# Scaling the nodes' own rows on GpSimd beside the fetch of the target values

**Profile.** One profiled execution on the slowest core, in us unless ns is written; L12 is line 12 of the kernel. 1 busy time (PEld: TensorE's weight loads), 2 busy tenths in 40 slices (PEclk: granted clock), 3 DMA queues, 4 the chain that ended last, 5 costly groups with the idle time before them and its releaser, 6 DMA issues. The chain is left out here.

```text
span 2808.9 us, 33100 instructions
## 1 busy us (share of the span) xinstructions
PE 2235.1 (80%) x7361; PEld 1112.2 (40%) x7362; DVE 2032.1 (72%) x4001; ACT 1478.9 (53%) x3808; POOL 1439.8 (51%) x1266
## 2 busy tenths in 40 slices
PE   1987647899996997849888963996599945699988
PEld 1744436644442443323333421332334314344445
DVE  6898875276666617966776992556599969799976
ACT  0137864488881004536653533663366635688854
POOL 0000000277771568987776996774377720577700
PEclk9979988999998999979999986998699975799999
DMA  2000040300003112338773335775111231577710
GB/s 103 23 1 1 1 152 10 106 3 3 3 3 138 32 33 66 127 134 276 209 260 94 134 138 187 211 211 139 14 46 44 47 121 53 159 208 204 199 42 26
DMA packets 128566, 278.03 MB, mean 99 GB/s; under 512 B 33761, under 2 KB 36598, under 8 KB 128442
## 3 DMA queue, kind: packets, MB, share of 16 engines
q0 software_dynamic: 62480, 150.74, 20.4%
q1 hardware_dynamic: 65962, 125.83, 12.5%
HBM read 208.77 MB, written 67.34 MB: 98 GB/s over the span
## 5 line engine op out<-in xcount | busy, mean ns | idle before, releaser
L1647 PE MATMUL ps<-rows,stage 128*128 128x512 f32 x704 | 350.4, 619 | 135.0 <-DMA rows<-rel_table,ix_src 122.0
L157 POOL DMA_INDIRECT recA<-rec_blk,pos_blk x170 | 417.9, 2459 | 72.6 <-issue 41.5
L1580 POOL DMA_INDIRECT rows<-rel_table,ix_src x352 | 344.1, 978 | 120.8 <-PE ps L1647 55.0
L1629 DVE TENSOR_TENSOR region<-region,ps 128x512 f32 x352 | 241.9, 687 | 135.1 <-PE ps L1647 105.4
L1483 POOL DMA_INDIRECT rows<-xt_table,ib x208 | 201.3, 968 | 206.9 <-ACT ib L1451 143.0
L2107 PE MATMUL ps<-region,own 128*128 128x512 f32 x640 | 284.4, 604 | 0.0
L1972 PE MATMUL ps<-region,rows 128*128 128x512 f32 x640 | 276.3, 593 | 0.0
L157 POOL DMA_INDIRECT recC<-rec_blk,pos_blk x170 | 226.2, 1331 | 72.6 <-issue 42.5
L1647 PEld LDWEIGHTS ps<-rows,stage 128*128 128x128 f32 x704 | 119.1, 192 | 363.1 <-issue 239.9
L1356 DVE TENSOR_REDUCE rows<-ps 128x8 f32<-128x1024 f32 x208 | 241.9, 1219 | 23.5 <-PE ps L1409 20.2
L1460 ACT ACTIVATE stage<-rows,region 128x64 f32<-128x64 f32 x832 | 220.4, 336 | 45.0 <-DMA rows<-xt_table,ib 32.4
(11 more groups left out here) (368 smaller groups left out, 4212.1 us busy)
## 6 DMA issues: line engine op xcount, KB each, us to landing
rel_table<-region SPq DMA_DIRECT2D x20, 1024.0 KB, 4.4
rel_table<-rows SPq DMA_DIRECT2D x20, 1024.0 KB, 4.0
xt_table<-stage SPq DMA_DIRECT2D x40, 256.0 KB, 2.1
region<-xt_table SPq DMA_DIRECT2D x10, 1024.0 KB, 13.7
region<-in_w SPq DMA_DIRECT2D x9, 1024.0 KB, 20.3
region<-in_spline_wT SPq DMA_DIRECT2D x8, 1024.0 KB, 7.7
region<-in_basis SPq DMA_DIRECT2D x8, 1024.0 KB, 8.7
count_table<-region SPq DMA_DIRECT2D x10, 640.0 KB, 2.9
```

What stands on the lines that cost most here:

```text
L157: pool.indirect_dma_start(out=self.table, out_offset=bass.IndirectOffsetOnAxis(ap=m.pos_blk[:, u, j:j + 1], axis=0), in_=m.rec_blk[:, u, j ...
L1580: pool.indirect_dma_start(out=m.rows[:, c % G, :], out_offset=None, in_=table, in_offset=bass.IndirectOffsetOnAxis(ap=index[:, c:c + 1], a ...
L1629: v.tensor_tensor(acc, acc, m.ps[:, 2 * s, :], op=ALU.add).then_inc(added, 1)
L1647: pe.matmul(m.ps[:, 2 * s, :], onehot[:, c % HOT, :], m.rows[:, g, :], start=True, stop=True).then_inc(summed, 1)
```

**Timings so far.**

- measured, median of 3: 2813.4 us (2799.6 to 2819.87)
- profiled execution, its time / its span: 2810.68 us / 2808.9 us
- VectorE / GpSimd busy in the span: 72% / 51%
- fetch of the target values: 2317.35 (first cast) to 2397.51 us (last addition), about 80 us
- 2330 to 2340 us (no products): TensorE / VectorE / ScalarE / GpSimd busy: 5.91 / 6.81 / 5.46 / 0.00 us
- 2350 to 2360 us (with products): the same: 5.72 / 10.00 / 5.67 / 0.00 us
- granted TensorE clock in both: 0.50
- VectorE's one-hots, 128x512 (L590): 52 of 713 ns
- VectorE's additions, 128x64 (L603, L609): 104 of 249 ns

**Computes.**

```python
logits = leaky_relu(al_s[src] + al_d[dst], 0.2)      # masked to the edges of relation r, plus one loop a node
m      = segment_max(logits, dst)
e      = exp(logits - m[dst]) * valid
denom  = segment_sum(e, dst)
out    = segment_sum(xt[src] * (e / denom[dst]), dst) + b_r
```

**Change tried.** The 40 products and the copy of the loops' weights leave VectorE's stream and become a stream of GpSimd's in the same block. VectorE's rounds, which had been written out one by one, become a loop with its first and last round in front and behind. GpSimd waits at the end for its own products.

```diff
-def target_values(m, nc, name, n_chunks, buckets, records, places, table, out, at_round=None, beside=None):
+def target_values(m, nc, name, n_chunks, buckets, records, places, table, out, beside=None):
...
-                if at_round:
-                    for i in range(rounds):
-                        body(i)
-                        at_round(v, i)
-                else:
-                    peeled(v, rounds, body)
+                peeled(v, rounds, body)
...
-            def start_sums(v, i):
-
-                if i == 0:
-                    v.tensor_copy(acc3[:, :, D:AW], self_w).then_inc(started, 1)
-                t = i - 2
-                if 0 <= t < T:
-                    v.wait_ge(own_in[t], 16)
+            def start_sums(pool):
+
+                pool.tensor_copy(acc3[:, :, D:AW], self_w).then_inc(started, 1)
+                for t in range(T):
+                    pool.wait_ge(own_in[t], 16)
                     for b in range(t * R4, (t + 1) * R4):
                         rows = acc3[:, b, 0:D].rearrange("p (h c) -> p h c", h=H)
-                        v.tensor_tensor(rows, rows, self_w[:, b, :].unsqueeze(2).broadcast_to([P, H, C]),
-                                        op=ALU.mult).then_inc(started, 1)
+                        pool.tensor_tensor(rows, rows, self_w[:, b, :].unsqueeze(2).broadcast_to([P, H, C]),
+                                           op=ALU.mult).then_inc(started, 1)
+                pool.wait_ge(started, 1 + T * R4)
...
-            target_values(m, nc, "v3", NCA, NBA, m.ra, m.maxA, tt, targets, at_round=start_sums)
+            target_values(m, nc, "v3", NCA, NBA, m.ra, m.maxA, tt, targets, beside=start_sums)
```

**After the run.** The edit cost 0.93% of the run time.

The kernel after takes 2838.7 us (median of four, 2829.57 to 2841.78), the kernel before, with one run more, 2809.0: the ratio is 1.0093, with a 95% interval of 1.0064 to 1.0123. That is slower by 0.9%, about 26 us; the two medians themselves are 29.7 us apart, and single runs of either kernel scatter over 12 to 20 us. The forecast was 2839 us.

A forecast was written before the change was run, and what follows sets the result against it. TensorE, ScalarE and their waits paced the stage before; with VectorE and GpSimd excluding each other, 54 + 46 + some 5 us make 105 in place of 80, 25 above the measured 2813.4: 2839 us, range 2809 to 2858.

The forecast's parts named there:

- Nothing to gain on VectorE: Target-value fetch: VectorE's sums already hidden, TensorE, ScalarE and their waits set the pace; four-step rounds 5.87 us without, 5.90 with.
- the tail: End of the target-value fetch: removing VectorE's 40 products gains only what the last round pays behind its four, about 2 us.
- The cost of a product on GpSimd: Target-value fetch: twice a 524 ns fill of 128x512 with handling, 1.1 to 1.2 us each, 46 us for 40 products.
- The exclusion: VectorE and GpSimd exclude each other: a GpSimd issue, otherwise 1.2 to 1.7 us, lasted 10.96 beside VectorE's 13.99 us of products.
- The sum: Target-value fetch, work end to end: 54 + 46 and some 5 us are 105 us in place of 80, 25 us more.
- that case: Target-value fetch: GpSimd gets between all VectorE's short operations, finishes early, leaves later gaps empty; up to 40 us more.

**Why the prediction was right.**

**The main cause.** GpSimd's 40 products hold VectorE up and with it the whole fetch of the target values. A GpSimd operation that reads SBUF and a VectorE operation with two SBUF inputs don't run beside each other for most of their length. VectorE's one-hots and additions, all that it does in the 52 steps of the stage, have two inputs, so they drop into lockstep with the products: a step of three took 3.45 us in place of about 1.47, and the stage 106.0 us in place of 80.5. Four kernels show it. With the products left out and everything else of the change kept, the stage took 80.2 us and the whole as long as before (ratio 1.0003, 0.9983 to 1.0024). With half of them left out the stage took 93.1 us (ratio 1.0055, 1.0036 to 1.0074), with all of them 106.0 (ratio 1.0093, 1.0064 to 1.0123). With 80 fills in their place, which keep GpSimd busy for 39.5 us and write the same rows but read nothing, VectorE's one-hots kept their 0.69 us; with 80 copies, which read one input, each one-hot beside them and most additions grew by 0.41 us.

**Nothing to gain on VectorE.** I said that its 40 products of 726 ns were hidden behind the waits between TensorE and ScalarE, by rounds that took 5.87 us without and 5.90 us with them. That held. In the forecast 2 us were still to be gained at the tail, behind the last four products. This term was mis-sized: without any products the stage is 0.3 us shorter. In the kernel before, the last four steps with the four products in front of them took 4.5 us, because TensorE and ScalarE had gone on meanwhile and VectorE caught up at 0.5 us a step; without products the same four steps take 4.3, at the pace of the other engines.

**The cost of a product on GpSimd.** From a fill of 128x512 at 524 ns I estimated 1.1 to 1.2 us. The shortest took 1.03 us, the median 1.04, and the 40 together 48.2 us (estimated 46). The records of neighbours overlap a little: beside VectorE's additions one product starts 1.00 us behind the other. So the 40 alone come to about 40 us, an estimate from that distance, and the rest of the 48.2 is their waiting for VectorE.

**The exclusion.** The forecast took it from one long GpSimd issue, 10.96 us beside 13.99 us of VectorE's two-input work. That was thin: the issue just before it ran beside the same VectorE work and took 1.67 us, and why one of the two was long wasn't tried. The exclusion is there for the products, and it holds VectorE up too, which was only assumed. The Trainium skill states it (SBUF — State Buffer, section "SBUF: two separate sides"): VectorE and GpSimd share one pair of ports, and a VectorE operation with two SBUF inputs contends only with a GpSimd operation that reads SBUF. The fills and the copies agree with that condition. The same section has the loser blocked for the whole instruction; here the measurement says less than that. Three products 1.00 us apart and a step of VectorE's at 0.87 us, strictly one behind the other, are 3.87 us; the step took 3.45. An addition of 0.22 us beside a product grew by 0.85 us, not by 1.00, and a product beside such an addition isn't longer at all. So about 0.15 us of each product lies outside the exclusion, and a short operation fits into it. That it is the handing over from one product to the next is my reading and not shown.

**The sum.** It gave 105 us for the stage, work put end to end: 54 of VectorE's own, 46 in which it stands behind the products, 5 for handing over and gaps. The stage took 106.0. The sum is right, but its makeup isn't. VectorE's own busy time is 54.5 us (the kernel without products), as said. Its busy time in the kernel after is 86.9 us, so it stood behind the products for 32.4 us, not 46. And it was idle for 19.1 us, not 5, nearly all of it (19.0 us) behind the last product: GpSimd got in between all of VectorE's short operations and was done at 48.6 us of the stage, so nothing was left to fill the later gaps. The forecast had named that case and priced it at up to 40 us more. It cost 25.8, since the wait was 0.81 us for each product. Of the 32.4 us, 4.4 went into waits that VectorE has anyway, so that its eleventh step ended 28.0 us later than without products (49.46 us into the stage against 21.49), and the steps behind caught up 2.2 us, the first of them at 0.87 us in place of 1.34. Two errors of about 14 us each cancelled: waiting put too high and idle time put too low. The size of the loss was forecast for the right cause, but that 105 met 106.0 is luck, and so is 2839 against 2838.7 us, since single runs of a kernel scatter over more than 10 us.

**What to carry to other kernels.**

Before work goes from VectorE to an idle GpSimd, look at what VectorE does at that time. If its operations have two SBUF inputs and GpSimd's would read SBUF, the two took turns here for most of each operation, and GpSimd's long ones set the pace; a fill that only writes left such operations alone. Two inputs aren't the only thing to look for: the casts from f32 to bf16 in front of the steps, with one input, grew from 0.49 to 1.22 us and more beside the products. And if the stage's period is the same with and without the work, as here (5.90 and 5.87 us), VectorE wasn't the limit and there was nothing to move. A VectorE that shows 10 us busy in 10 with half of its usual number of instructions is waiting, not working: read the count and the mean beside the busy time.

**What the hardware showed that I had not expected.**

- A train of GpSimd products doesn't keep VectorE out until its end: VectorE got one operation in between every two products. Each product lengthened exactly one VectorE operation: with 40 products 40 are longer than alone (14 one-hots, 21 additions and the five operations in front of them), with 20 products 20.
- The waiting stands in the records as the length of the VectorE operation (0.22 us became 1.06 to 1.08), not as idle time in front of it, so the list of waits in this stage doesn't name GpSimd as the cause of any.
- Fills, which hold no two-input operation up, stretched two one-input casts from f32 to bf16 from about 0.5 to 2.36 and 2.27 us at the start of the stage, longer than one fill of 0.53. The third cast took 0.85 us and the fourth its usual 0.49. Which of the casts' properties makes them wait wasn't tried.
